# Who issues the weight loads of the first eight overflow tiles

### Which function is being tuned?

```python
logits = x @ router_weight.T                      # 2048 tokens, 64 experts
probs = softmax(logits)
top_v, top_i = jax.lax.top_k(probs, 8)
comb = zeros((T, 64)).at[arange(T)[:, None], top_i].add(top_v)
def body(acc, inputs):                            # for each expert
    w_gu, w_d, c = inputs
    gate, up = jnp.split(x @ w_gu.T, 2, axis=-1)
    y = silu(gate) * up @ w_d.T
    return (acc + c[:, None] * y, None)
out, _ = jax.lax.scan(body, jnp.zeros_like(x), (gate_up_proj, down_proj, comb.T))
```

### Which lines change?

ScalarE, once `table_ready` is set, goes through overflow tiles 0 to 7, looks up each tile's expert and issues its weight load, and only then enters its loop. In the loop it issues no weights for tiles 4 to 7 any more. SyncE issues no weights for tiles 0 to 7, only their rows. From tile 8 on nothing changes.

```diff
@@ SyncE, load_over
-                own_weights = j in SP_LOADS or isinstance(n, int) and n < AHEAD
+                own_weights = j in SP_LOADS and not (isinstance(n, int) and n < NB)
@@ ScalarE, load_over
-                if ahead_j not in SP_LOADS:
+                if ahead_j not in SP_LOADS and not (isinstance(n, int) and n < NB - AHEAD):
@@ ScalarE, ahead of the stages
-            run_over(act, over_count(act), load_over, up_over)
+            n_over = over_count(act)
+            for m in range(NB):
+                with act.If(n_over > m):
+                    e = act.value_load(table[0:1, OV_E + m:OV_E + m + 1], min_val=0, max_val=E - 1)
+                    load_over_weights(act, e, m)
+            run_over(act, n_over, load_over, up_over)
```

### What does the profiler show before the change?

One profiled execution on the slowest core, in us unless ns is written; L12 is line 12 of the kernel. 1 busy time (PEld: TensorE's weight loads), 2 busy tenths in 40 slices (PEclk: granted clock), 3 DMA queues, 4 the chain that ended last, 5 costly groups with the idle time before them and its releaser, 6 DMA issues.

```text
span 631.0 us, 12927 instructions
## 1 busy us (share of the span) xinstructions
PE 497.3 (79%) x3176; PEld 359.1 (57%) x3187; DVE 302.1 (48%) x955; ACT 279.6 (44%) x701; POOL 393.6 (62%) x335
## 2 busy tenths in 40 slices
PE   6899999898989887349995997897887978878500
PEld 2456566564655555227774886676666766656400
DVE  3477798888879785513443232222222323212205
ACT  2477877686776752202331443333333433333200
POOL 1212044757657767776557587878878787868730
PEclk9899999999999997766998899999998999999855
DMA  9910727677493967969998399999999999999878
GB/s 305 329 48 19 218 94 215 200 213 233 148 278 130 307 216 223 338 198 325 269 271 216 63 205 256 264 257 260 248 261 245 262 240 263 248 249 236 160 184 306
DMA packets 92815, 141.98 MB, mean 225 GB/s; under 512 B 9824, under 2 KB 74848, under 8 KB 92768
## 3 DMA queue, kind: packets, MB, share of 16 engines
q1 hardware_dynamic: 62208, 90.50, 46.3%
q0 software_dynamic: 26816, 39.67, 31.1%
q10 hardware_dynamic: 3744, 11.27, 5.0%
HBM read 71.54 MB, written 69.86 MB: 224 GB/s over the span
## 4 chain that ended last, share of the span: by engine, by line
PE 27%; DMA 24%; issue 16%; POOL 10%; DVE 10%; DVEq 5%; SPq 5%; ACT 3%; POOLq 1%; ACTq 0%
DMA acc<-y,xt 13%; PE psS L1225 6%; POOL acc L585 5%; DMA xt<-rows 4%; PE psS L1013 4%; POOL rows L549 3%; DVE neg_max L753 3%; PE psS L1031 2%; PE psM L1090 2%; DMA out_dram<-y,xt 2%; PE psM L1216 2%; DMA xt_o<-rows 2%; DMA rows<-row_sb,slot_ix 2%; SPq L487 1%; PE psS L990 1%
## 5 line engine op out<-in xcount | busy, mean ns | idle before, releaser
L585 POOL DMA_INDIRECT acc<-y,xt x96 | 149.9, 1561 | 43.2 <-issue 24.4
L549 POOL DMA_INDIRECT rows<-row_sb,slot_ix x128 | 123.5, 965 | 44.5 <-issue 36.8
L1225 PE MATMUL psS<-xtT,w_sb 128*128 128x256 f32 x512 | 125.5, 389 | 0.0
L1225 PEld LDWEIGHTS psS<-xtT,w_sb 128*128 128x128 f32 x512 | 95.2, 196 | 11.2 <-issue 0.3
L957 DVE TENSOR_TENSOR hid<-gate,psS 128x256 f32<-128x256 f32 x64 | 26.9, 421 | 153.1 <-ACT gate L720 153.1
L605 ACT ACTIVATE pp<-psS,neg_max 128x128 f32<-128x128 f32 (+1 forms) x256 | 84.9, 445 | 20.5 <-DVE neg_max L753 20.4
L1216 PE MATMUL psM<-consts_sb,xt 128*128 128x128 f32 x256 | 42.3, 291 | 42.4 <-DMA xt<-rows 36.4
L1013 PE MATMUL psS<-qkx 64*128 64x512 f32 x192 | 55.3, 652 | 16.7 <-DVE pp L761 14.0
L532 POOL TENSOR_TENSOR qk<-rot_a,rot_b 128x272 f32<-128x272 f32 x16 | 12.5, 778 | 89.0 <-DVE rot_b L785 88.9
L753 DVE TENSOR_REDUCE neg_max<-psS 128x2 f32<-128x512 f32 (+1 forms) x96 | 61.1, 682 | 13.4 <-PE psS L1017 13.1
L1216 PEld LDWEIGHTS psM<-consts_sb,xt 128*128 128x128 f32 x256 | 29.9, 146 | 61.1 <-DMA xt<-rows 43.5
(11 more groups left out here) (145 smaller groups left out, 741.4 us busy)
## 6 DMA issues: line engine op xcount, KB each, us to landing
w_sb<-wexpert SPq DMA_DIRECT2D x64, 384.0 KB, 5.5
rows<-zeros SPq DMA_DIRECT2D x64, 321.0 KB
xt<-rows SPq DMA_DIRECT2D x64, 321.0 KB, 4.6
w_all<-wexpert ACTq DMA_DIRECT2D x18, 384.0 KB, 5.2
acc<-zeros SPq DMA_DIRECT2D x18, 256.0 KB
w_all<-wexpert SPq DMA_DIRECT2D x10, 384.0 KB, 5.2
xt_o<-rows SPq DMA_DIRECT2D x28, 80.2 KB, 4.7
x_sb<-x SPq DMA_DIRECT2D x8, 256.0 KB, 4.2
```

The costliest lines, as they stand in the source:

```text
L549: nc.gpsimd.indirect_dma_start(rows, bass.IndirectOffsetOnAxis(ap=slot_ix[:, par, t, k:k + 1], axis=0), row_sb[:, par, t, :], None).then_i ...
L585: nc.gpsimd.indirect_dma_start(acc[ACC_OF[j]], bass.IndirectOffsetOnAxis(ap=xt[:, j, a, ID:ID + 1].bitcast(U32), axis=0), y[:, j, a, :], N ...
L1225: last = mm(psG[j % 2][:, gu * SLOTS:(gu + 1) * SLOTS], w_sb[:, j, c * 2 * F + gu * F:c * 2 * F + (gu + 1) * F], xtT[:, j % 2, c, :], star ...
```

### How long did it take before?

| what | value |
|---|---|
| time, median of 3 (range) | 632.37 us (629.62 to 633.48) |
| the profiled execution: its time, its span | 632.87 us, 631.0 us |
| busy in the span: PE, DVE, ACT, POOL | 79%, 48%, 44%, 62% |
| granted TensorE clock, mean | 0.925 |
| overflow stage: first row load issued, last `y_o` written | 273.56 us, 341.12 us |
| first transpose of the main stage | 346.19 us |

### What did the forecast say?

SyncE's issuing was taken to bound the overflow stage's start, TensorE alone the pace afterwards; -1.7 us or somewhat more against +0.7 to +2.7 us gave 632.0 us, with 8 chances in 10 for 627.0 to 637.0.

### What happened to the run time?

The kernel needs nearly the same time, 0.42% less.

| | before | after |
|---|---|---|
| time, median of 20 runs each (range) | 631.18 us (627.76 to 635.49) | 628.6 us (624.49 to 635.34) |
| ratio after / before, 95% interval | | 0.9958 (0.9938 to 0.9977) |
| the profiled execution: its time, its span | 632.87 us, 631.0 us | 630.92 us, 629.1 us |
| granted TensorE clock, mean | 0.925 | 0.929 |

What follows compares the result with a forecast made beforehand.

Steps and rivals of the forecast that it cites:

- no change that matters: Whole kernel: the overflow stage ends where it did, within 2 us; 632 us, chance 0.75 for within 1%.
- SyncE's issuing bounds the start of the overflow stage: First 20 us of the overflow stage: each weight load takes 1.28 us of SyncE's time, five loads about 6.4 us.
- ScalarE's prologue makes the start 0.7 to 2.7 us late: Overflow start: eight loads on ScalarE delay tile 0's copy by 4.5 to 6.5 us, the first up projection by 0.7 to 2.7.
- the size of what is given back: Overflow stage on TensorE: earlier rows give back at most 1.69 us of steady idle time and a little at the junction.
- a little at the junction: Junction of overflow tiles 8 to 13: earlier rows can give back a little there, no size given.
- the way to a faster time, by the clock: Overflow start: TensorE's first tiles, fed without gaps, reach full clock earlier, about 626 us; faster by over 1%: 0.12.
- the main stage starts and ends with it: Main stage: it starts and ends with the overflow stage, whose end stays within 2 us.

### Why the forecast of no change that matters came out near, with two wrong steps

The measured outcome is a gain of 0.42% (628.6 against 631.18 us, ratio 0.9938 to 0.9977). Its main cause: SyncE, free of the weight loads of the first overflow tiles, issues their rows earlier, TensorE no longer waits for them and is at its upper clock 16 instead of 23 us after the table of tiles, and the first `y` of the main stage, the first result that GpSimd adds there, is ready 81.3 us after the table instead of 84.5. In the profiled execution before, the first add of the main stage hung on that `y` (1.60 us behind it); after, it hangs on GpSimd (4.25 us behind the `y`), which is done with its overflow adds and the empty rounds of their loop at 83.9 us, against 84.0 before. So only a part of the 3.2 us is paid out.

**The step that SyncE's issuing bounds the start of the overflow stage was right.** With SyncE's loads left as they were and TensorE's waits filled with matmuls whose result nothing reads, the clock was at 2.4 GHz from 6 us after the table on; an up projection took 1.13 us instead of 2.07, TensorE waited up to 1.14 us for the rows of a tile, and the time was 0.35% above before (0.07 to 0.63), not below. The Trainium skill, page "DMA: Bandwidth & Descriptors", section "Issuing engines are not separate DMA queues", says that transfers started by different engines run on the same 16 DMA engines, and that issuing from several engines only saves the time that the sequencer needs to start them. The trace agrees as to the issuing time: SyncE issued the rows of the first six tiles 2.7 us apart before, and with the weight loads gone it issued nine loads of rows 1.9 us apart. The same weights and rows were loaded, and in the 5 us from 4.7 us after the table on the DMA engines moved 354 GB/s instead of 244.

**The step that ScalarE's prologue makes the start 0.7 to 2.7 us late was right in kind and slightly small.** ScalarE took 1.37 us for each load, at the upper end of the 1.1 to 1.4 us allowed, its first copy came 6.6 us later (4.5 to 6.5 forecast) and the first up projection 2.8 us later (0.7 to 2.7 forecast).

**The step that failed first is the size of what is given back.** The forecast took the idle time of the steady part, 1.69 us, "and a little at the junction" as all that earlier rows could give. It did not price the tiles between the first and the steady part. Before, up projections 1 to 4 came 3.5 us apart, because rows landed so and because TensorE ran at 1.2 GHz (granted clock 0.50 until 294 us of the span), at which a tile takes it 3.3 us; with the rows at hand they came 2.0 us apart, the clock at 2.4 GHz from 284 us on. From 2.8 us late at up projection 0 the stage came to 2.3 us early at up projection 5, so that these tiles gave back 5.1 us. The steady part gave next to nothing (29.44 us busy of 31, against 29.31).

The forecast had named this as the way to a faster time, by the clock, for 626 us. The clock rose early as that said, but it is not the cause by itself: raised alone it gave nothing (0.07 to 0.63% above before). Nor would rows alone have given these 5.1 us, by the 3.3 us that a tile takes at 1.2 GHz. With one gap of 0.46 us put into the changed kernel, the clock rose 3.5 us later, TensorE's stage ended 1.7 us later, and the time was 0.9969 of before (0.9941 to 0.9996). Why the clock rose when it did is open: in the kernel before with only its main stage held back, whose overflow stage starts unchanged, it too rose 16 us after the table, amid waits of 0.5 to 1.3 us for rows, and the tiles came no earlier for it.

**The step that failed second is "the main stage starts and ends with it".** The main stage on TensorE started 2.7 us earlier, but the end does not hang on that alone. GpSimd adds every tile's result into DRAM, first 28 overflow adds, then 128 main ones, and from the first main add on all eight profiled executions needed 272 to 275 us. In the main stage GpSimd sets the pace, with 3.7 us for a tile against 3.0 us on TensorE. So the time follows the start of that add, which came 1.6 us behind the later of TensorE's first `y` and GpSimd's way out of its overflow loop. Holding TensorE back ahead of the main stage, so that this `y` came 8.3 us later, cost the changed kernel 6.1 us, and 8.7 us cost the kernel before 8.5 us: the changed kernel has 2.65 us to spare there, the kernel before has none. Holding back GpSimd's overflow adds instead, by 7 us at the last one, cost the changed kernel 5.0 us; TensorE came later with them, but the first main add followed GpSimd, 3.0 us behind the `y`. Each of these costs is known to 2 us or a little over; what tells the two sides apart is the profiles. And with only four loads moved to ScalarE TensorE was earlier still (first `y` at 80.8), and the time, 0.9971 of before (0.9942 to 0.9999), no lower: the add stayed at 85.5.

**What stays open is the exact share.** In the two profiled executions the first main add moved only from 86.1 to 85.5 us after the table, 0.5 us, and from there to the end the kernel after took 1.6 us longer, while the timed gain is 2.7 us with 1.4 to 3.9 in its interval. GpSimd left its overflow loop between 82.4 and 85.1 us from one execution to the next where nothing held its adds back. At 82.4, in the run with the one gap, the first main add came at 84.0, 2.1 us earlier than before; at 85.1 an earlier `y` would give nothing. That would carry the gain from nothing to some 2 us by execution, but with one profile of each kernel it is argued and not shown.

The two wrong steps worked against each other: 5.1 us given back where 1.7 us "or somewhat more" was forecast, and then only a part of the result passed on. That is why the time still lay inside the forecast range of 627 to 637 us; to that extent it is luck.

### What carries over to other kernels?

Before pricing a change in one stage, look for the first instruction of the next stage on the engine that sets the pace there, and ask which of its waits ends last and by how much the next one trails: that slack, and not the length of the stage, bounds the gain. Count as a wait also what an engine's own instruction stream has to go through first, here the empty rounds of a loop. Where one queue issues a small load that is needed at once and a large one that is needed later, giving the large one to an engine that was idle anyway helped here, and no more of them need move than the start can use: as far as the intervals tell, four loads did here what eight did. A short wait per tile on a profile (0.25 to 0.38 us here) can hide a supply that is no faster than the engine at its low clock; fill the wait or raise the clock, and it shows.

### What did the runs show that I had not expected?

- An add trails the `y` that it adds by 1.60 us in every execution where that `y` is the last thing waited for (before, and both runs with the main stage held back). Where GpSimd was the later side, the first main add trails the last overflow add by 5.0 to 6.3 us, although that add occupies GpSimd for 1.42 us only. The rest is no wait for a transfer: six empty rounds of the overflow loop take GpSimd 3.8 us, and from its wait for `y` to the add there are 1.6 us more.
- Between the last matmul of the overflow stage and the first of the main stage TensorE does nothing for 5.7 us in both kernels, where the profile names no wait but "issue" (340.45 to 346.19 before, 334.80 to 340.54 after). Its sequencer, too, goes through the six empty rounds of the loop in that time, at 0.74 us each. No run leaves the loop early, so what that would give is not shown.
- The instant at which the table was written differed by 4.5 us (267.6 to 272.0) between executions of kernels that do the same up to there, more than the whole effect under study.
